# A ViT tower in fp32 on one core: the attention's mask is added by VectorE as it reads the scores, not by an identity product into each score bank

## The chip, the core and the metric

The kernel runs on one core of a Trainium2 chip. Its engines are TensorE (PE, the matrix engine; PEld in the rows is its weight load), VectorE (DVE), ScalarE (ACT), GpSimd (POOL) and SyncE (SP, which issues DMAs). Each runs its own program in order and waits for others on semaphores. Matrix products go from SBUF into PSUM; VectorE and ScalarE read PSUM. The metric is the device time of one execution in microseconds, lower is better; the time of a kernel is the median of its runs.

## What is computed

64 images of 96x96 pixels become 37 tokens each (36 patches and a class token) of 256 features. Then come four residual layers: attention, a sparse feed-forward layer with one expert a token, a Mamba-2 mixer, and a sparse feed-forward layer with two experts a token. The change touches the attention:

```python
HEADS, HEAD_DIM = 16, 64
q = (x @ Wq).reshape(N, S, HEADS, HEAD_DIM).transpose(0, 2, 1, 3)   # k and v likewise
scale = 1.0 / np.sqrt(HEAD_DIM)
logits = jnp.einsum('nhid,nhjd->nhij', q, k) * scale
causal = 1000000000.0 * (jnp.tril(jnp.ones((S, S))) - 1.0)
attn = jax.nn.softmax(logits + causal[None, None, :, :], axis=-1)
out = jnp.einsum('nhij,nhjd->nhid', attn, v)
return out.transpose(0, 2, 1, 3).reshape(N, S, HEADS * HEAD_DIM) @ Wo + bo
```

The output is compared with this reference in fp32.

## The kernel before

The 64 images are worked in 22 tiles (NT) of three images: 111 token rows (TT), one tile's scores being 111x111 for each of 16 heads. The additive mask is 0 where query and key lie in the same image and the key is not later, and -8e9 elsewhere. So it covers both causality and the other two images of the tile. It is the same for all tiles and heads. `mask_f32` holds it four times side by side (111x444), fp32, loaded in the stage before; `mask` is its bf16 copy, made once by VectorE at the start of the stage (line 679).

The layers are stages with a barrier between them. The attention stage runs from about 100 to 500 us of the profiled span. Every engine runs a loop over steps t, 0 to 26, and at each step does a hand-written list of pieces, each for the tile t minus a lag (`run` with its list of pairs of lag and function). The order of these lists is the order of the work on each engine. TensorE's list at step t:

- `values(0)`, tile t-2, into psP
- `output`, tile t-4: 24 products with Wo into psO
- `turn(0)`: transposes of four heads of P, tile t-3, into psT; `values(1)`, tile t-2; `turn(1)`, tile t-3
- `scores(0)`, tile t-2: the scores of 8 heads into half 0 of psS (lines 568 to 583)
- `turn(2)`, `mix(0)` (P times V into psO), `turn(3)`, all tile t-3
- `scores(1)`, tile t-2, into half 1 of psS; `mix(1)`, tile t-3
- `queries_keys`, for even t below NT only, for tiles t and t+1 together: 8 units of 12 products into psP

psS has two halves, each of two banks; psO is one bank, which mix(0), mix(1) and output use in turn. `mix(1)` waits until VectorE has taken the rest of mix(0) out of it (`oT_rest`), and `output` waits for the same of mix(1).

VectorE's list at step t: `add` (bias and residual, tile t-4), `shift(0)` (t-2), `rest(0)` (t-3), `shift(1)` (t-2), `rest(1)` (t-3), `scale(0)`, `scale(1)` (t-2), and the moments of tile t-5. `shift` reduces the maximum of each row of scores (top, line 687) and subtracts it into s (line 691). ScalarE then takes the exponential of s (line 669), and `scale` sums, inverts and multiplies (lines 701 to 705). `rest` forms oTl, what is lost when psO is rounded into oTh (line 714). Behind a wait on its engine everything in the list waits too.

In `scores` each bank first gets the mask by a product of the bf16 identity and `mask` (line 573), which sets the bank, and the q and k products add to it (line 580). TensorE waits there on `shifted`, that is until VectorE has read the same half of the tile before for the second time.

Of the kernel before, what the change touches and what calls it, by code (L numbers as in the profile page):

```python
# [13 lines left out]
ALU = mybir.AluOpType  # L14
# [3 lines left out]
BF16 = mybir.dt.bfloat16  # L18
# [4 lines left out]
TT = PER * TOK  # L23
# [45 lines left out]
def reused(eng, sem, i, depth, per=1, extra=0):  # L69

    if isinstance(i, int) and i < depth:
        return
    eng.wait_ge(sem, (i - depth + 1) * per + extra)
# [379 lines left out]
def attention(g, weights, split):  # L453

    nc, a, sb, pb, sem, h, xT, ident = (g[k] for k in ("nc", "a", "sb", "pb", "sem", "h", "xT", "ident"))
    identb = g["identb"]
    U = 4
    with ExitStack() as c:
        bo, mask_f32 = (weights[n] for n in ("bo", "mask_f32"))
        mask = sb("mask", [128, 4 * TT], BF16, c=c)  # L460
        xh, xl = (sb(n, [128, 2, KD, 2 * TT], F32R, c=c) for n in ("xh", "xl"))
        qk = sb("qk", [128, 2, 2 * KI, 2 * TT], c=c)
        v = sb("v", [128, 2, INNER], c=c)
        s = sb("s", [128, 2, HEADS, TT], c=c)
# [5 lines left out]
        psS = pb("psS", [128, 2, 2, 512], c=c)  # L470
# [2 lines left out]
        psO = pb("psO", [128, 512], c=c)  # L473
        xh_done = sem("xh_done", c)
        xl_done = sem("xl_done", c)
        mask_done = sem("mask_done", c)
        proj_filled = sem("proj_filled", c)
        proj_freed = sem("proj_freed", c)
        scores_done = sem("scores_done", c)
# [1 line left out]
        shifted = sem("shifted", c)  # L481
# [4 lines left out]
        pT_filled = sem("pT_filled", c)  # L486
# [11 lines left out]
        def v_unit(i, k, n):  # L498
            if k % 2 == 0:
                return i * 6 + 8 + n  # L500
            return i * 6 + 12 + n - (8 if isinstance(i, int) and i == NT - 1 else 0)
# [19 lines left out]

        @block.tensor
        def _(pe):
            weights.wait(pe)
            pe.wait_ge(mask_done, 1)

            pe.wait_ge(split.low_done, len(Split.NAMES))

            def free_unit(u):
                if not (isinstance(u, int) and u < 2):  # L530
                    pe.wait_ge(proj_freed, u - 1)

            def product(out, lhs, rhs, chunks=KD):

                for kc in range(chunks):
                    (lh, ll), (rh, rl) = lhs(kc), rhs(kc)
                    for n, (p, q) in enumerate(((lh, rh), (lh, rl), (ll, rh))):
                        mm = nc.tensor.matmul(out, p, q, start=kc + n == 0, stop=kc == chunks - 1 and n == 2)  # L538
                return mm

            def values(n):
                def fn(i, k):

                    free_unit(v_unit(i, k, n))
                    at = slice((k % 2) * TT, (k % 2 + 1) * TT)
                    product(psP[0:TT, n % 2, :],
                            lambda kc: [x[:, (k // 2) % 2, kc, at] for x in (xh, xl)],
                            lambda kc: [w["Wv"][:, kc, n * 512:(n + 1) * 512] for w in (split.high, split.low)])\
                        .then_inc(proj_filled, 1)
                return fn  # L550

            def queries_keys(t, k):
                if k % 2:
                    return
                pe.wait_ge(xh_done, t + 2)
                pe.wait_ge(xl_done, t + 2)
                for n in range(8):
                    free_unit(qk_unit(t, n))
                    for half in range(2):
                        ch = 2 * n + half  # L560
                        w = Split.NAMES[ch // KI]
                        at = slice((ch % KI) * 128, (ch % KI + 1) * 128)
                        mm = product(psP[:, n % 2, half * 2 * TT:(half + 1) * 2 * TT],
                                     lambda kc: [m[w][:, kc, at] for m in (split.high, split.low)],
                                     lambda kc: [x[:, (k // 2) % 2, kc, :] for x in (xh, xl)])
                    mm.then_inc(proj_filled, 1)

            def scores(hf):
                def fn(i, k):
                    pe.wait_ge(proj_freed, qk_unit(i if k % 2 == 0 else i - 1, 7) + 1)  # L570
                    reused(pe, shifted, i, 1, 2, hf - 1)
                    for p in range(2):
                        nc.tensor.matmul(psS[0:TT, hf, p, 0:4 * TT], identb[0:TT, 0:TT], mask[0:TT, :],
                                         start=True, stop=False)
                    for j in range(4):
                        ch = hf * 4 + j
                        for p in range(2):
                            q = qk[64 * p:64 * p + 64, (k // 2) % 2, ch, (k % 2) * TT:(k % 2 + 1) * TT]
                            kk = qk[64 * p:64 * p + 64, (k // 2) % 2, KI + ch, (k % 2) * TT:(k % 2 + 1) * TT]
                            mm = nc.tensor.matmul(psS[0:TT, hf, p, j * TT:(j + 1) * TT], q, kk,  # L580
                                                  start=False, stop=j == 3)
                    mm.then_inc(scores_done, 1)
                return fn

            def turn(q):
                def fn(i, k):
                    pe.wait_ge(prob_done, i * 2 + q // 2 + 1)
                    if q or not isinstance(i, int) or i:
                        pe.wait_ge(pT_kept, i * 4 + q)
                    for j in range(4):  # L590
                        mm = nc.tensor.transpose(psT[0:TT, j * TT:(j + 1) * TT], s[0:TT, k % 2, 4 * q + j, :],  # L591
                                                 ident[0:TT, 0:TT])
                    mm.then_inc(pT_filled, 1)
                return fn

            def mix(hf):
                def fn(i, k):
                    pe.wait_ge(pT_kept, i * 4 + 2 * hf + 2)
                    if hf == 0:
                        pe.wait_ge(proj_freed, v_unit(i, k, 1) + 1)  # L600
                        reused(pe, h_done, i, 1)
                    else:
                        pe.wait_ge(oT_rest, i * 2 + 1)
                    for j in range(4):
                        for p in range(2):
                            head = 2 * (4 * hf + j) + p
                            mm = nc.tensor.matmul(psO[64 * p:64 * p + 64, j * TT:(j + 1) * TT],
                                                  v[0:TT, k % 2, head * HD:(head + 1) * HD],
                                                  pT[0:TT, 8 * hf + 4 * p + j, :], start=True, stop=True)
                    mm.then_inc(oT_filled, 1)  # L610
                return fn

            def output(i, k):
                pe.wait_ge(oT_rest, i * 2 + 2)
                product(psO[0:TT, 0:D], lambda ch: [o[:, k % 2, ch, :] for o in (oTh, oTl)],
                        lambda ch: [w["Wo"][:, ch, :] for w in (split.high, split.low)], KI).then_inc(wo_done, 1)

            run(pe, NT, U, [(2, values(0)), (4, output), (3, turn(0)), (2, values(1)), (3, turn(1)), (2, scores(0)),
                            (3, turn(2)), (3, mix(0)), (3, turn(3)), (2, scores(1)), (3, mix(1)),
                            (0, queries_keys)])  # L620
# [55 lines left out]
        @block.vector  # L676
        def _(dve):
            weights.wait(dve)
            nc.vector.tensor_copy(mask[0:TT, :], mask_f32[0:TT, :]).then_inc(mask_done, 1)

            def shift(hf):
                def fn(i, k):
                    dve.wait_ge(scores_done, i * 2 + hf + 1)
                    reused(dve, shifted, i, 1, 2, hf - 1)
                    src = psS[0:TT, hf, :, 0:4 * TT].rearrange("q p (j t) -> q p j t", j=4)
                    tv = top[0:TT, hf, 0:8]
                    nc.vector.tensor_reduce(tv.rearrange("q (p j) -> q p j", p=2), src, AX.X, ALU.max)\  # L687
                        .then_inc(top_done, 1)
                    dve.wait_ge(top_done, i * 2 + hf + 1)
                    reused(dve, pT_filled, i, 2, 4, 0)  # L690
                    nc.vector.tensor_tensor(
                        s[0:TT, k % 2, 8 * hf:8 * hf + 8, :].rearrange("q (p j) t -> q p j t", p=2), src,
                        tv.rearrange("q (p j) -> q p j", p=2).unsqueeze(3).broadcast_to([TT, 2, 4, TT]),
                        ALU.subtract).then_inc(shifted, 1)
                return fn
# [1372 lines left out]
```

## Time and profile before

| | us |
|---|---|
| median of 3 runs | 1621.91 |
| lowest and highest | 1621.36, 1624.66 |
| the profiled execution | 1627.26 |
| its span in the profile | 1625.5 |
| TensorE busy | 1333.5 |
| VectorE busy | 945.2 |
| ScalarE busy | 790.5 |
| GpSimd busy | 450.4 |

The busy times belong to the profiled execution. Engines run side by side, so they add up to more than the span. A matmul's duration in the rows overlaps with the next one's: matmuls are pipelined, and the spacing of their starts tells what one costs. The granted clock (PEclk) is that of TensorE as a share of 2.4 GHz.

### The profile page before, as it was taken

Reading aid. Unit: us, or ns where it says so; the run is one execution under the profiler, and the core shown is the slowest. Engines: PE = TensorE matmul, PEld = TensorE weight load, DVE = VectorE, ACT = ScalarE, POOL = GpSimd, SP = SyncE. Lnnn points to the kernel's source line nnn. Section 1 sums busy time; section 2 is a strip of 40 time slices with the busy share of each in tenths; the row PEclk is TensorE's granted clock in tenths of the full one; section 3 lists DMA queues with packets and bytes.
Section 4 is the critical chain, followed back from the end, with each engine's and each line's share of the span. In section 5 each row is a group of like instructions: output and inputs, shape, how many; then the busy total and the mean of one; then the engine's idle time right before and its main releaser. Section 6 shows DMA issues by size and latency. Waiting matters only on the chain. (4 is left out here: it accounts for less than half of the span.)

```text
span 1625.5 us, 31292 instructions
## 1 busy us (share of the span) xinstructions
PE 1333.5 (82%) x10198; PEld 1182.4 (73%) x10198; DVE 945.2 (58%) x1516; ACT 790.5 (49%) x1558; POOL 450.4 (28%) x507
## 2 busy tenths in 40 slices
PE   7789999999995469998347888988863699999990
PEld 5578888888874469998335656666562599999990
DVE  3535566666574735555664667767557355555555
ACT  0224444444441148776354444444331477777770
POOL 1310000000003212221344657666420122222214
PEclk9889999999995579999568999989986699999995
DMA  7300000000002153432300000000010512241227
GB/s 238 102 1 2 1 1 1 1 0 0 0 1 75 42 195 133 158 94 81 83 0 1 1 0 1 1 1 1 1 47 16 188 37 94 93 148 38 90 88 183
DMA packets 44627, 91.01 MB, mean 56 GB/s; under 512 B 10748, under 2 KB 31001, under 8 KB 39944
## 3 DMA queue, kind: packets, MB, share of 16 engines
q1 hardware_dynamic: 32656, 66.46, 12.8%
q0 software_dynamic: 6720, 18.36, 3.6%
q10 hardware_dynamic: 5176, 5.24, 1.0%
q8 instruction: 42, 0.69, 0.2%
q14 instruction: 33, 0.27, 0.1%
HBM read 189.51 MB, written 16.60 MB: 127 GB/s over the span
## 5 line engine op out<-in xcount | busy, mean ns | idle before, releaser
L1878 PE MATMUL ffn_ps<-ffn_xbT,ffn_w 128*128 128x128 f32 x2240 | 266.6, 278 | 1.1 <-DMA ffn_bias<-in_b 1.1
L1878 PEld LDWEIGHTS ffn_ps<-ffn_xbT,ffn_w 128*128 128x128 f32 x2240 | 260.7, 195 | 1.5 <-issue 1.5
L1914 ACT ACTIVATE ffn_hid<-ffn_ps,ffn_bias 128x128 f32<-128x128 f32 x560 | 159.8, 369 | 90.9 <-PE ffn_ps L1878 90.9
L1944 DVE TENSOR_TENSOR ffn_hid_low<-ffn_hid,ffn_hid_high 128x1024 fp32r<-128x1024 f32 x70 | 85.8, 1225 | 202.8 <-ACT ffn_hid_high L1920 202.8
L1949 DVE TENSOR_TENSOR ffn_w_low<-ffn_w,ffn_w_high 128x2048 fp32r<-128x2048 f32 x70 | 160.5, 2293 | 38.3 <-ACT ffn_w_high L1926 38.3
L1891 PE MATMUL ffn_ps<-ffn_w_high,ffn_hid_high 128*128 128x256 f32 x560 | 166.6, 297 | 12.7 <-issue 6.7
L1786 POOL DMA_INDIRECT ffn_y_rows<-ffn_yb,ffn_target x70 | 69.3, 990 | 340.2 <-DVE ffn_yb L1938 340.2
L1891 PE MATMUL ffn_ps<-ffn_w_low,ffn_hid_high 128*128 128x256 f32 x560 | 159.9, 286 | 0.0
L1891 PE MATMUL ffn_ps<-ffn_w_high,ffn_hid_low 128*128 128x256 f32 x560 | 159.9, 285 | 0.0
L1926 ACT ACTIVATE ffn_w_high<-ffn_w 128x2048 fp32r<-128x2048 f32 x70 | 133.1, 1901 | 0.2 <-DMA ffn_w<-in_W 0.2
L1891 PEld LDWEIGHTS ffn_ps<-ffn_w_high,ffn_hid_high 128*128 128x128 f32 x560 | 108.9, 194 | 18.7 <-issue 18.7
L1891 PEld LDWEIGHTS ffn_ps<-ffn_w_low,ffn_hid_high 128*128 128x128 f32 x560 | 109.2, 195 | 0.0
L1891 PEld LDWEIGHTS ffn_ps<-ffn_w_high,ffn_hid_low 128*128 128x128 f32 x560 | 108.9, 194 | 0.0
L1777 POOL DMA_INDIRECT ffn_xb<-ffn_x_rows,ffn_source x70 | 68.3, 976 | 144.0 <-POOLq L96 103.0
L687 DVE TENSOR_REDUCE top<-psS 111x8 f32<-111x888 f32 x44 | 47.6, 1083 | 76.0 <-PE psS L580 76.0
L515 POOL CAST xh<-xT 128x444 fp32r (+1 forms) x11 | 6.1, 554 | 306.6 <-PE psP L538 304.3
L651 ACT ACTIVATE pT<-psT 111x444 f32<-111x444 f32 x88 | 47.5, 540 | 85.1 <-PE psT L591 84.8
L640 ACT ACTIVATE qk<-psP 128x444 f32<-128x444 f32 x88 | 47.7, 542 | 62.1 <-PE psP L538 60.9
L1920 ACT ACTIVATE ffn_hid_high<-ffn_hid 128x1024 fp32r<-128x1024 f32 x70 | 74.1, 1059 | 2.2
L402 PE MATMUL psE<-tok_wT,patches 128*111 128x256 f32 x264 | 63.9, 396 | 12.8 <-DMA patches<-in_patchesT 11.5
L291 PE MATMUL ln_psT<-ident,ln_xn 111*128 111x111 f32 x132 | 30.8, 326 | 50.0 <-DVE ln_xn L281 40.5
L1472 DVE SCALAR_TENSOR_TENSOR m_xbc<-m_raw,conv_w,m_xbc 128x444 f32<-128x444 f32 (+1 forms) x108 | 65.2, 675 | 5.5 <-ACT m_xbc L1385 5.5
(259 smaller groups left out, 3383.6 us busy)
## 6 DMA issues: line engine op xcount, KB each, us to landing
ffn_w<-in_W SPq DMA_DIRECT2D x140, 1024.0 KB
ffn_bias<-in_b SPq DMA_DIRECT2D x70, 128.0 KB
patches<-in_patchesT SPq DMA_DIRECT2D x22, 333.0 KB
ffn_yg<-ffn_y_rows SPq DMA_DIRECT2D x21, 288.0 KB, 5.3
ffn_x_rows<-xr SPq DMA_DIRECT2D x22, 111.0 KB
ffn_x_rows<-ln_xn SPq DMA_DIRECT2D x22, 111.0 KB
out<-h SPq DMA_DIRECT2D x7, 288.0 KB
ffn_xb<-ffn_x_rows,ffn_source POOLq DMA_INDIRECT x70, 2.9
```

Source lines behind the costliest of these rows:

```text
L402: mm = nc.tensor.matmul(psE[0:TT, k % 2, 0:D], patches[:, k, kc, :], wT[:, kc, :], start=kc == 0, stop=kc == KP - 1)
L640: nc.scalar.activation(qk[:, (k // 2) % 2, 2 * n:2 * n + 2, :], psP[:, n % 2, 0:4 * TT].rearrange("p (c t) -> p c t", c=2), ACT.Copy).then ...
L1472: nc.vector.scalar_tensor_tensor(out=dst, in0=raw[:, ch, 0:images, tap:tap + TOK], scalar=conv_w[:, ch, tap:tap + 1], in1=dst, op0=ALU.mul ...
L1777: pool.indirect_dma_start(xb[:, b % 2, j, :], None, self.x_rows, bass.IndirectOffsetOnAxis(ap=self.source[:, at:at + 1], axis=0))\
L1786: pool.indirect_dma_start(self.y_rows, bass.IndirectOffsetOnAxis(ap=self.target[:, at:at + 1], axis=0), yb[:, d % 2, j, :], None).then_inc ...
L1878: mm = nc.tensor.matmul(ps1[:, (s * NU + u) % 4, q * BLOCK:(q + 1) * BLOCK], w1[:, s, kc, f * 128:(f + 1) * 128], xbT[:, s, kc, :], start= ...
L1891: mm = nc.tensor.matmul(ps2[:, (s * SUB + j) % 2, 0:D], x[:, s, f, j * 128:(j + 1) * 128], w[:, s, f, :], start=f + m == 0, stop=f == KF - ...
L1914: ins = nc.scalar.activation(hid[:, f, :], ps1[:, (s * NU + u) % 4, q * BLOCK:(q + 1) * BLOCK], ACT.Silu, bias=bias1[:, s, f:f + 1])
L1920: nc.scalar.activation(hidh[:, s, :, :], hid[:, :, :], ACT.Copy).then_inc(hid_high, 1)
L1926: nc.scalar.activation(w2h[:, s, :, :], w2[:, s, :, :], ACT.Copy).then_inc(w2_high, 1)
L1944: nc.vector.tensor_tensor(hidl[:, k % 2, :, :], hid[:, :, :], hidh[:, k % 2, :, :].bitcast(F32), ALU.subtract).then_inc(hid_low, 1)
L1949: nc.vector.tensor_tensor(w2l[:, k % 2, :, :], w2[:, k % 2, :, :], w2h[:, k % 2, :, :].bitcast(F32), ALU.subtract).then_inc(w2_low, 1)
```

## The change

The identity products are gone. VectorE adds `mask_f32` as it reads the scores from PSUM and writes the sum into s; the maximum is then taken over s, and the subtraction is made in s, in place. A score product now sets its columns (`start=True, stop=True`). TensorE's wait for a free half of psS is on the new semaphore `masked`, which the add raises, and no longer on `shifted`. VectorE waits on `masked` between the add and the reduction. Its wait for s to be free (`pT_filled`) stands ahead of the add. The bf16 copy of the mask is gone, and with it TensorE's wait for that and for the two loads of `weights`; VectorE still waits for those.

```diff
--- before.py
+++ after.py
@@ -457,7 +457,6 @@
     U = 4
     with ExitStack() as c:
         bo, mask_f32 = (weights[n] for n in ("bo", "mask_f32"))
-        mask = sb("mask", [128, 4 * TT], BF16, c=c)
         xh, xl = (sb(n, [128, 2, KD, 2 * TT], F32R, c=c) for n in ("xh", "xl"))
         qk = sb("qk", [128, 2, 2 * KI, 2 * TT], c=c)
         v = sb("v", [128, 2, INNER], c=c)
@@ -473,7 +472,7 @@
         psO = pb("psO", [128, 512], c=c)
         xh_done = sem("xh_done", c)
         xl_done = sem("xl_done", c)
-        mask_done = sem("mask_done", c)
+        masked = sem("masked", c)
         proj_filled = sem("proj_filled", c)
         proj_freed = sem("proj_freed", c)
         scores_done = sem("scores_done", c)
@@ -521,9 +520,6 @@
 
         @block.tensor
         def _(pe):
-            weights.wait(pe)
-            pe.wait_ge(mask_done, 1)
-
             pe.wait_ge(split.low_done, len(Split.NAMES))
 
             def free_unit(u):
@@ -568,17 +564,14 @@
             def scores(hf):
                 def fn(i, k):
                     pe.wait_ge(proj_freed, qk_unit(i if k % 2 == 0 else i - 1, 7) + 1)
-                    reused(pe, shifted, i, 1, 2, hf - 1)
-                    for p in range(2):
-                        nc.tensor.matmul(psS[0:TT, hf, p, 0:4 * TT], identb[0:TT, 0:TT], mask[0:TT, :],
-                                         start=True, stop=False)
+                    reused(pe, masked, i, 1, 2, hf - 1)
                     for j in range(4):
                         ch = hf * 4 + j
                         for p in range(2):
                             q = qk[64 * p:64 * p + 64, (k // 2) % 2, ch, (k % 2) * TT:(k % 2 + 1) * TT]
                             kk = qk[64 * p:64 * p + 64, (k // 2) % 2, KI + ch, (k % 2) * TT:(k % 2 + 1) * TT]
                             mm = nc.tensor.matmul(psS[0:TT, hf, p, j * TT:(j + 1) * TT], q, kk,
-                                                  start=False, stop=j == 3)
+                                                  start=True, stop=True)
                     mm.then_inc(scores_done, 1)
                 return fn
 
@@ -676,20 +669,23 @@
         @block.vector
         def _(dve):
             weights.wait(dve)
-            nc.vector.tensor_copy(mask[0:TT, :], mask_f32[0:TT, :]).then_inc(mask_done, 1)
 
             def shift(hf):
                 def fn(i, k):
                     dve.wait_ge(scores_done, i * 2 + hf + 1)
-                    reused(dve, shifted, i, 1, 2, hf - 1)
-                    src = psS[0:TT, hf, :, 0:4 * TT].rearrange("q p (j t) -> q p j t", j=4)
+                    reused(dve, pT_filled, i, 2, 4, 0)
+                    src = s[0:TT, k % 2, 8 * hf:8 * hf + 8, :].rearrange("q (p j) t -> q p j t", p=2)
+                    nc.vector.tensor_tensor(
+                        src, psS[0:TT, hf, :, 0:4 * TT].rearrange("q p (j t) -> q p j t", j=4),
+                        mask_f32[0:TT, :].rearrange("q (j t) -> q j t", j=4).unsqueeze(1)
+                        .broadcast_to([TT, 2, 4, TT]), ALU.add).then_inc(masked, 1)
+                    dve.wait_ge(masked, i * 2 + hf + 1)
                     tv = top[0:TT, hf, 0:8]
                     nc.vector.tensor_reduce(tv.rearrange("q (p j) -> q p j", p=2), src, AX.X, ALU.max)\
                         .then_inc(top_done, 1)
                     dve.wait_ge(top_done, i * 2 + hf + 1)
-                    reused(dve, pT_filled, i, 2, 4, 0)
                     nc.vector.tensor_tensor(
-                        s[0:TT, k % 2, 8 * hf:8 * hf + 8, :].rearrange("q (p j) t -> q p j t", p=2), src,
+                        src, src,
                         tv.rearrange("q (p j) -> q p j", p=2).unsqueeze(3).broadcast_to([TT, 2, 4, TT]),
                         ALU.subtract).then_inc(shifted, 1)
                 return fn
```

VectorE's order in a step of the attention stage; psS holds scores, s the scores in SBUF, oTl belongs to `rest`. Before:

```order
L687 TENSOR_REDUCE top<-psS 111x8
L691 TENSOR_TENSOR s<-psS,top 111x888
L714 TENSOR_TENSOR oTl<-psO,oTh 128x444
L687 TENSOR_REDUCE top<-psS 111x8
L691 TENSOR_TENSOR s<-psS,top 111x888
L714 TENSOR_TENSOR oTl<-psO,oTh 128x444
L701 TENSOR_REDUCE total<-s 111x8
```

The same place now:

```order
L678 TENSOR_TENSOR s<-psS,mask_f 111x888
L684 TENSOR_REDUCE top<-s 111x8
L687 TENSOR_TENSOR s<-s,top 111x888
L710 TENSOR_TENSOR oTl<-psO,oTh 128x444
L678 TENSOR_TENSOR s<-psS,mask_f 111x888
L684 TENSOR_REDUCE top<-s 111x8
L687 TENSOR_TENSOR s<-s,top 111x888
L710 TENSOR_TENSOR oTl<-psO,oTh 128x444
L697 TENSOR_REDUCE total<-s 111x8
```

One pass more stands ahead of each oTl, and reduction and subtraction read s.

TensorE's order from turn(1) to mix(1) of a step (psT: transposes, psS: scores, psO from pT and v: mix). Before:

```order
L591 MATMUL psT<-ident,s 111x111 x4
L573 MATMUL psS<-mask,identb 111x444 x2
L580 MATMUL psS<-qk 111x111 x8
L591 MATMUL psT<-ident,s 111x111 x4
L607 MATMUL psO<-pT,v 64x111 x8
L591 MATMUL psT<-ident,s 111x111 x4
L573 MATMUL psS<-mask,identb 111x444 x2
L580 MATMUL psS<-qk 111x111 x8
L607 MATMUL psO<-pT,v 64x111 x8
```

And now:

```order
L584 MATMUL psT<-ident,s 111x111 x4
L573 MATMUL psS<-qk 111x111 x8
L584 MATMUL psT<-ident,s 111x111 x4
L600 MATMUL psO<-pT,v 64x111 x8
L584 MATMUL psT<-ident,s 111x111 x4
L573 MATMUL psS<-qk 111x111 x8
L600 MATMUL psO<-pT,v 64x111 x8
```

The pair ahead of each group of scores is gone, and nothing else has changed its place.

## Rows read from the trace of the kernel before

**Rows 1.** The page, busy time, share of the span and instructions.

```profile
PE 1333.5 (82%) x10198; PEld 1182.4 (73%) x10198; DVE 945.2 (58%) x1516; ACT 790.5 (49%) x1558; POOL 450.4 (28%) x507
```

**Rows 2.** Busy time by stretch: PE, PEld, DVE, ACT, POOL (instructions), PEclk, DMA, GB/s.

```profile
300.00:400.00 100.00, 98.94 (x945) 86.19 (x945) 62.35 (x85) 45.03 (x78) 4.73 (x6) 1.00 0.00 0
```

**Rows 3.** Waits, 100 to 500 us: who waits for whom, total us, times, longest.

```profile
DVE top L687 <- PE psS L580: 76.0, 43, 19.4
...
PE psO L538 <- DVE oTl L714: 7.1, 13, 1.9
```

**Rows 4.** Groups, 200 to 400 us: busy us, mean ns | idle before.

```profile
L687 DVE TENSOR_REDUCE top<-psS 111x8 f32<-111x888 f32 x24 | 26.0, 1083 | 30.6 <-PE psS L580 30.6
L691 DVE TENSOR_TENSOR s<-psS,top 111x888 f32<-111x888 f32 x24 | 26.0, 1083 | 1.7
...
L701 DVE TENSOR_REDUCE total<-s 111x8 f32<-111x888 f32 x23 | 24.6, 1071 | 14.0 <-ACT s L669 14.0
...
L714 DVE TENSOR_TENSOR oTl<-psO,oTh 128x444 fp32r<-128x444 f32 x24 | 14.6, 610 | 0.0
...
L573 PE MATMUL psS<-mask,identb 111*111 111x444 bf16 x46 | 12.4, 351 | 0.0
```

**Rows 5.** TensorE in order of time: start, length in us, [idle before].

```profile
306.26 0.55 PE L591 MATMUL psT<-ident,s 111*111 111x111 f32 x4
306.64 0.54 PE L573 MATMUL psS<-mask,identb 111*111 111x444 bf16 x2
307.11 1.03 PE L580 MATMUL psS<-qk 64*111 64x111 f32 x16
308.08 0.64 PE L591 MATMUL psT<-ident,s 111*111 111x111 f32 x4
308.65 0.99 PE L607 MATMUL psO<-pT,v 111*64 111x111 f32 x16
...
311.47 0.99 PE L607 MATMUL psO<-pT,v 111*64 111x111 f32 x16
...
314.37 0.37 PE L538 MATMUL psO<-Wo_high,oTh 128*111 128x256 f32 x1 [0.35 <-DVE oTl L714]
...
320.89 0.64 PE L591 MATMUL psT<-ident,s 111*111 111x111 f32 x4
...
324.29 0.99 PE L607 MATMUL psO<-pT,v 111*64 111x111 f32 x16
...
343.84 0.64 PE L591 MATMUL psT<-ident,s 111*111 111x111 f32 x4
```

**Rows 6.** VectorE in order of time.

```profile
308.28 1.08 DVE L687 TENSOR_REDUCE top<-psS 111x8 f32<-111x888 f32 x1 [3.11 <-PE psS L580]
309.49 1.08 DVE L691 TENSOR_TENSOR s<-psS,top 111x888 f32<-111x888 f32 x1
310.49 0.61 DVE L714 TENSOR_TENSOR oTl<-psO,oTh 128x444 fp32r<-128x444 f32 x1
311.59 1.08 DVE L687 TENSOR_REDUCE top<-psS 111x8 f32<-111x888 f32 x1 [0.49 <-PE psS L580]
312.71 1.08 DVE L691 TENSOR_TENSOR s<-psS,top 111x888 f32<-111x888 f32 x1
313.71 0.61 DVE L714 TENSOR_TENSOR oTl<-psO,oTh 128x444 fp32r<-128x444 f32 x1
314.24 1.07 DVE L701 TENSOR_REDUCE total<-s 111x8 f32<-111x888 f32 x1
...
319.70 0.42 DVE L722 TENSOR_TENSOR h<-h,psO 111x256 f32 x1
```

**Rows 7.** Busy time by stretch, columns as in rows 2.

```profile
490.00:500.00 10.00, 8.07 (x48) 7.19 (x45) 1.90 (x4) 1.62 (x3) 0.00 (x0) 0.51 0.00 0
1000.00:1010.00 10.00, 8.04 (x48) 6.10 (x46) 5.31 (x8) 5.13 (x10) 7.19 (x10) 1.00 0.01 2
```

## Prediction

> **What bounds the kernel now.** The change touches only the attention stage, so the chain of work that ended last, which runs through the last stage, says nothing about it. I read four views of that stage. First the busy time by stretch: between 300 and 400 us the matrix engine (TensorE, PE in the rows) is busy 98.94 of 100 us and VectorE (DVE) 62.35 [rows 2]. Over the whole span the shares are 82% and 58% [rows 1]. That invites the reading "VectorE has room for one more pass". Second, who waits for whom from 100 to 500 us [rows 3]: VectorE waits 76.0 us for scores, so on average it does have room; but TensorE already waits 13 times for VectorE's oTl (7.1 us). The third and fourth views, the instructions of TensorE and of VectorE in order of time, show why, and the forecast rests on them.
>
> The steps alternate. An even step holds the query and key products, an odd one does not. I put time zero of a step at the end of its first half of scores, which is the start of the transposes that follow them. In the odd step zero is 308.08, in the even one 320.89, in the next odd one 343.84 [rows 5]. So a short interval is 12.81 us, and a long one 22.95.
>
> In a short interval VectorE runs [rows 6], counted from zero: reduce 0.20, subtract 1.41, oTl of the first half 2.41 to 3.02 (it lasts 0.61 [rows 4]), second reduce 3.51, second subtract 4.63, oTl of the second half 5.63 to 6.24. TensorE stands right behind [rows 5]: the second mix (P times V into psO) starts at 3.39 and needs the first oTl, since both halves share psO; the output product starts at 6.29 and needs the second oTl. The first of these has about 0.3 us of slack. The second is already late: 0.05 us lie between the end of oTl (314.32) and the product (314.37), whose row shows 0.35 us of waiting. In VectorE's program oTl stands behind the work on the scores of the same half. Whatever the change adds to that work moves both oTl.
>
> **What the change removes.** 88 identity products, two ahead of each of 44 score groups [rows 4]. By their starts a pair takes 0.47 us (306.64 to 307.11 [rows 5]). Not all of this need come back, since the row shows what a switch to 64-row operands costs only together with it. The interval from the transposes through the pair to the scores is 0.85 (306.26 to 307.11); another switch from transposes to such products took 0.57 (308.08 to 308.65), which would leave a gain of 0.28. I take the middle, 0.38, and keep 0.28 and 0.47 as ends. Were nothing else moved, the gain would be 44 x 0.38 = 16.7 us. The cast of the mask (once, on VectorE) and TensorE's wait for it go too; the cast starts long before the first scores, and I price both at nothing.
>
> **What it adds.** Per half, one VectorE pass over 111x888 elements, from PSUM and a broadcast mask into s, and a wait by VectorE on its own result. The nearest row for its duration is the subtract, also PSUM in and s out, 1083 ns. That second operand is small, but a full second operand adds nothing: oTl reads two whole tensors of 444 elements and takes 610 ns, so (1083 - 610) / 444 = 1.07 ns an element, the same slope [rows 4]. The step from one dependent pass to the next is 1.12 us (311.59 to 312.71) or 1.21 us (308.28 to 309.49) [rows 6]. I take 1.12 for the new one and keep 1.21 as the upper end. 44 such passes are 48 us of VectorE time; only their place matters.
>
> Now reduce and subtract read s instead of PSUM. The reduce over s of the softmax sum takes 1071 ns against 1083 [rows 4], and the scale over s takes 1083, as the subtract from PSUM does. So nothing comes back here. The Trainium skill, "VectorE: DVE Perf Modes", section "Rules for kernel authors", advises copying PSUM to SBUF first where many operations follow, and its errata table (same page) gives a fixed term of 120 cycles from PSUM and 58 from SBUF. By that, two passes would each be 65 ns shorter, and my estimate of the sum would fall by 33 halves x 0.13 = 4 us; the rows show 12 ns at most for one of them, and I go by the rows.
>
> **The new order of a short interval**, by the same steps. VectorE: mask add 0.20, reduce 1.32, subtract 2.53, first oTl 3.53 to 4.14. TensorE would be ready for the second mix at 3.39 - 0.38 = 3.01, and starts it at 4.19: a new wait of 1.2 us. The second mask add follows 0.53 behind the start of oTl (as 314.24 follows 313.71), at 4.06; its scores have been ready since about 3.1. Reduce 5.18, subtract 6.30, second oTl 7.30 to 7.91. Output product 7.96, against 6.29: **1.67 us later**. TensorE is ready for it before that, at most 4.19 + (314.37 - 311.47) = 7.09. Of 2 x 1.12 = 2.24 us of new passes, 0.57 are absorbed by VectorE's old idle time ahead of the second reduce. From output to the next zero it was 12.81 - 6.29 = 6.52, and is now 6.52 - 0.38 = 6.14. The short interval becomes 14.10: **+1.29 us**.
>
> Does VectorE itself keep up? From the second oTl's start (313.71) to the end of the last piece of the step (319.70 + 0.42) it was 6.41, so VectorE is free at 7.30 + 6.41 = 13.71, and the next scores stand ready at 14.10. There is 0.4 us left, so it is not the bound of the whole step, but nearly.
>
> **A long interval.** The second mix starts at 4.19 where it stood at 3.40 (324.29 - 320.89), so +0.79; the query and key products behind it cover the second oTl (7.91 at the latest, and they last to beyond 15). The first pair of the next step is gone: -0.38. **+0.41 us.** Queued behind the waiting mix is all of TensorE's program, so the delay is passed on in full.
>
> **The sum.** There are 22 tiles, with scores in steps 2 to 23. Between them lie 11 short intervals (odd steps 3 to 21, and step 22, which has no query products any more), 9 long ones (4 to 20), and one from step 2 to 3, where no earlier tile waits: it only loses three pairs, step 2's two and the first of step 3, -1.14. Behind the last scores the output product is again 1.67 later. 11 x 1.29 + 9 x 0.41 - 1.14 + 1.67 = 14.2 + 3.7 + 0.5 = **+18.4 us**. Counted the other way: 16.7 are saved and 35.1 are lost in waits. The profiled execution took 1627.26 us with a span of 1625.5; it would be 1645.7. The median of the runs is 1621.91, 5.35 lower, and gives **1640.3 us**, 1.1% slower.
>
> **The ends.** The added pass at 1.21 instead of 1.12: 12 x 0.18 + 9 x 0.09 = +3.0. The saving of a pair at 0.47 or 0.28: 23 x 0.09 = -2.1 or 23 x 0.10 = +2.3. So 16.3 to 23.7, or 1638 to 1646. A restart of TensorE after 21 new waits, at up to 0.1 each, adds 2. The runs of before spread over 3.3 us, and stages behind may shift by as much.
>
> **Rivals.** (1) *VectorE's room is real, and the kernel gets faster.* For it speak 62 us of 100 and the 76.0 us of waiting for scores. It is true if the second mix does not have to wait for the first oTl; the point that decides is 0.3 us of slack against 1.12 of added work. It would give 1621.9 - 16.7 = 1605. Against it: the second oTl is late already in 13 places. 6%. A half-way case, where TensorE's new waits about equal its saving (within 0.2%), 4%.
> (2) *TensorE's clock falls.* The granted clock is 1.00 (2.4 GHz) through this stage [rows 2], and no stretch between 100 and 480 us has waits such as the short interval will have, twice some 1.2 us within 5. At the end of the stage, where the last tiles leave TensorE waiting between groups, the clock granted from 490 to 500 us was 0.51, the lower level (1.2 GHz); in the later stage it worked with waits between and had 1.00 (1000 to 1010 us) [rows 7]. A matmul took 8.07 / 48 = 0.168 us in the one and 98.94 / 945 = 0.105 in the stage. If the fall lasts through the 24 output and 12 value products of each of 11 short steps, it adds 36 x 0.063 x 11 = 25 us: 1665. 8%. The Trainium skill, "TensorE: Matmul & The Clock Gate", section "A second HAM failure mode: psum-queue depth-cycling", tells of a kernel whose small idle times between groups made the clock swing between its two levels; by that rule this rival would hold, and the row of 1000 to 1010 us speaks against it.
> (3) *VectorE becomes the bound of the short step* if the dependent steps are longer than taken by more than the 0.4 us left. Each further 0.1 us costs 12 x 0.1 = 1.2 us. It lies within the range and I count it with the forecast, which has 82%.
>
> **Numbers.** The range of 8 in 10 is 1633 to 1652: the ends above, widened for the spread of runs, the restarts and the stages behind; the two rivals of 1605 and 1665 lie outside. A measurement tells 0.2% (3.2 us) from no change. Slower 0.90 (forecast and clock), same 0.04, faster 0.06.
>
> **What would show it.** TensorE's row for the mix gets a wait for oTl in about 21 places, near 1.2 us each; the wait of the output product for oTl rises to over 1 us in 12. The short interval is 14.1 us, the long one 23.4. VectorE's busy time grows by 47 us and that of the identity products is gone. The add takes 1.08 us and the reduce over s the same. If the mix does not wait, rival 1 holds; if output products lie 0.2 us apart, rival 2. If the add's duration differs from 1.08 by x, the time differs by about 33x; that would be the first step to doubt.

## The result, and the profile after

| | before | changed |
|---|---|---|
| median of 4 runs each, us | 1623.29 | 1644.63 |
| lowest to highest | 1621.36 to 1628.97 | 1642.62 to 1647.16 |
| ratio | | 1.0119 (95%: 1.0093 to 1.0145) |
| profiled execution, us (span) | 1627.26 (1625.5) | 1644.42 (1642.6) |

The changed kernel is 1.2% slower; 1.1% slower was forecast, 1640.3 us, with 1633 to 1652 as the range.

The page of the changed kernel: TensorE has lost 20 us of work, VectorE has gained 46, as against [rows 1].

```profile
PE 1313.5 (80%) x10110; PEld 1173.9 (71%) x10110; DVE 990.8 (60%) x1559; ACT 789.8 (48%) x1558; POOL 451.7 (28%) x507
```

The same stretch of the attention stage as in [rows 2], columns as there:

```profile
300.00:400.00 100.00, 91.17 (x867) 82.01 (x866) 67.42 (x88) 43.77 (x75) 4.72 (x6) 1.00 0.00 0
```

TensorE was busy 98.94 us there and is now busy 91.17. Its clock is still at 1.00, so what it has lost is waiting, not speed. The waits of the changed kernel from 100 to 516 us, for [rows 3] (who waits for whom: total us, times, longest):

```profile
PE psO L600 <- DVE oTl L710: 23.3, 22, 1.1
...
PE psO L534 <- DVE oTl L710: 16.0, 13, 2.7
...
PE psP L534 <- ACT qk L633: 1.2, 1, 1.2
```

The first row is the second mix: it never waited for oTl before and now does so 22 times, 1.06 us each. The second is the output product, 7.1 us before. The third is a wait that the forecast did not have; it comes up below.

The groups, 200 to 400 us, for [rows 4]: the new pass (L678), the reduction and the subtraction that now read s, and oTl.

```profile
L687 DVE TENSOR_TENSOR s<-s,top 111x888 f32<-111x888 f32 x22 | 23.8, 1083 | 0.8
...
L684 DVE TENSOR_REDUCE top<-s 111x8 f32<-111x888 f32 x22 | 23.7, 1078 | 0.8
L678 DVE TENSOR_TENSOR s<-psS,mask_f 111x888 f32<-111x888 f32 x22 | 23.7, 1078 | 19.3 <-PE psS L573 19.3
...
L710 DVE TENSOR_TENSOR oTl<-psO,oTh 128x444 fp32r<-128x444 f32 x22 | 13.5, 613 | 0.0
```

TensorE in order of time in a short interval, for [rows 5]; its zero is 315.40, the next one 329.40.

```profile
313.95 0.55 PE L584 MATMUL psT<-ident,s 111*111 111x111 f32 x4
314.44 1.03 PE L573 MATMUL psS<-qk 64*111 64x111 f32 x16
315.40 0.64 PE L584 MATMUL psT<-ident,s 111*111 111x111 f32 x4
...
319.60 0.99 PE L600 MATMUL psO<-pT,v 111*64 111x111 f32 x16 [1.11 <-DVE oTl L710]
...
323.26 0.37 PE L534 MATMUL psO<-Wo_high,oTh 128*111 128x256 f32 x1 [1.09 <-DVE oTl L710]
...
329.40 0.64 PE L584 MATMUL psT<-ident,s 111*111 111x111 f32 x4
```

VectorE at the same place, for [rows 6]:

```profile
315.61 1.08 DVE L678 TENSOR_TENSOR s<-psS,mask_f 111x888 f32<-111x888 f32 x1 [2.76 <-PE psS L573]
316.73 1.08 DVE L684 TENSOR_REDUCE top<-s 111x8 f32<-111x888 f32 x1
317.84 1.08 DVE L687 TENSOR_TENSOR s<-s,top 111x888 f32<-111x888 f32 x1
318.84 0.61 DVE L710 TENSOR_TENSOR oTl<-psO,oTh 128x444 fp32r<-128x444 f32 x1
319.37 1.07 DVE L678 TENSOR_TENSOR s<-psS,mask_f 111x888 f32<-111x888 f32 x1
320.48 1.08 DVE L684 TENSOR_REDUCE top<-s 111x8 f32<-111x888 f32 x1
321.59 1.08 DVE L687 TENSOR_TENSOR s<-s,top 111x888 f32<-111x888 f32 x1
322.59 0.61 DVE L710 TENSOR_TENSOR oTl<-psO,oTh 128x444 fp32r<-128x444 f32 x1
...
329.61 1.08 DVE L678 TENSOR_TENSOR s<-psS,mask_f 111x888 f32<-111x888 f32 x1 [0.61 <-PE psS L573]
```

Seven passes run without a gap of idle time from the first mask add to the second oTl, and TensorE stops twice for them. The mix starts 4.20 us from zero (3.39 before), the output product 7.86 (6.29 before). The interval is 14.00 (12.81 before).

Where the 17.1 us of span went, each stretch taken from the order of time in both traces:

| stretch | before | changed | difference | forecast |
|---|---|---|---|---|
| up to the last value product ahead of the first scores | 110.41 | 109.99 | -0.4 | 0 |
| from there to the first zero of an odd step (129.34; 129.01) | 18.93 | 19.02 | +0.1 | -1.1 |
| 11 short intervals | 140.89 | 153.58 | +12.7 | +14.2 |
| 9 long intervals | 206.47 | 210.32 | +3.9 | +3.7 |
| last zero to the output product behind it | 6.29 | 7.76 | +1.5 | +1.7 |
| from there to the next stage's first pass (502.32; 518.08) | 19.33 | 17.41 | -1.9 | 0 |
| all later stages | 1123.2 | 1124.5 | +1.3 | 0 |

The loss is made where it was forecast, in the short intervals above all.

### The profile page after: what moved, and what is told of

Same layout as the page of the kernel before. It is cut to its first block and busy times, and to the rows that moved or that the text cites. A ratio compares the mean times of both kernels' runs of the same rounds, so it can differ in the third digit from the quotient of the medians.

```text
span 1642.6 us, 31117 instructions
## 1 busy us (share of the span) xinstructions
PE 1313.5 (80%) x10110; PEld 1173.9 (71%) x10110; DVE 990.8 (60%) x1559; ACT 789.8 (48%) x1558; POOL 451.7 (28%) x507
## 5 line engine op out<-in xcount | busy, mean ns | idle before, releaser
L1887 PEld LDWEIGHTS ffn_ps<-ffn_w_high,ffn_hid_high 128*128 128x128 f32 x560 | 109.4, 195 | 18.4 <-issue 18.4
L678 DVE TENSOR_TENSOR s<-psS,mask_f 111x888 f32<-111x888 f32 x44 | 47.4, 1078 | 57.3 <-PE psS L573 57.3
```

Of the source, the lines that this page charges most:

```text
L1887: mm = nc.tensor.matmul(ps2[:, (s * SUB + j) % 2, 0:D], x[:, s, f, j * 128:(j + 1) * 128], w[:, s, f, :], start=f + m == 0, stop=f == KF - ...
```

## The experiments

The theory (O in the expectations): TensorE loses because oTl stands behind the work on the scores in VectorE's list, so each pass added there moves the second mix and the output product. The rivals: VectorE's busy time as such (C), or something that has nothing to do with the pass (R). All kernels were compared with the kernel before on the same chip. Besides the ratio, the intervals between zeros are a sharp measure: within a kernel those between about 250 and 450 us repeat to some 0.03 us, and it is these that are given (the steps ahead of them and the last ones can differ; in the changed kernel they are 0.09 shorter).

**The removal alone.** No mask at all.

```diff
-                    for p in range(2):
-                        nc.tensor.matmul(psS[0:TT, hf, p, 0:4 * TT], identb[0:TT, 0:TT], mask[0:TT, :],
-                                         start=True, stop=False)
...
-                                                  start=False, stop=j == 3)
+                                                  start=True, stop=True)
```

> The kernel before without its 88 identity products and without any mask (the attention is unmasked, the only part left out). It prices the removal alone. Theory O (order: the second oTl of a step stands in VectorE's program behind the work on the scores, and TensorE waits for it): a pair of identity products costs 0.36 us, but in the 11 short intervals the output product is already held by the second oTl, so only the pair ahead of the first scores comes back there; in the 9 long ones the second mix starts at 3.07 instead of 3.39. Sum 11 x 0.36 + 9 x 0.69 + 1.1 = 11 us less than before. Plain count (every pair comes back): 44 x 0.36 = 16 us less. Rival C (VectorE's busy time as such sets the short step): no gain in the short intervals at all, about 7 us less.

Measured: 1609.8 us against 1626.4, ratio 0.9895 (0.9864 to 0.9925), which is 17 us less; the short interval is 12.06, the long one 22.35. So the removal gives back what the plain count says. O's 11 us were too few, and C's 7 were further off. Where O was worked out wrongly is seen in VectorE's order of time at zero 298.82:

```profile
299.03 1.08 DVE L684 TENSOR_REDUCE top<-psS 111x8 f32<-111x888 f32 x1 [2.73 <-PE psS L577]
...
301.97 1.08 DVE L684 TENSOR_REDUCE top<-psS 111x8 f32<-111x888 f32 x1
303.08 1.08 DVE L688 TENSOR_TENSOR s<-psS,top 111x888 f32<-111x888 f32 x1
304.08 0.61 DVE L711 TENSOR_TENSOR oTl<-psO,oTh 128x444 fp32r<-128x444 f32 x1
```

The second reduction starts 3.15 from zero instead of 3.51 and the second oTl ends at 5.87 instead of 6.24. Before, VectorE waited 0.49 us for these scores [rows 6], so scores that come 0.36 earlier move its chain 0.36 earlier, and the output product with it (5.92 instead of 6.29). A pair ahead of the second half of the scores is on the path too, by way of VectorE. In the changed kernel this does not happen, since VectorE has no idle time left there.

**The pass alone.** The changed kernel with the identity products put back.

```diff
+                    for p in range(2):
+                        nc.tensor.matmul(psS[0:TT, hf, p, 0:4 * TT], identb[0:TT, 0:TT], mask[0:TT, :],
+                                         start=True, stop=False)
...
-                                                  start=True, stop=True)
+                                                  start=False, stop=j == 3)
...
+            nc.vector.tensor_copy(mask[0:TT, :], mask_f32[0:TT, :]).then_inc(mask_done, 1)
```

> The changed kernel with the identity products kept beside the new pass (the mask is added twice, which changes no probability). It prices the pass alone, against before. Theory O: output product at 7.86 from the zero of a short step instead of 6.29, second mix at 4.20 instead of 3.39: 12 x 1.57 + 9 x 0.81 = 26 us more than before. Rival R (VectorE has room for the pass; the loss comes from somewhere else, such as the score products writing their columns without a bank set before): about 0.

Measured: 1651.6 us, ratio 1.0157 (1.0127 to 1.0187), 25 us more. The mix starts at 4.20 and the output product at 7.86, as expected, and R falls: the pass itself is the cost. TensorE in its order of time, at zero 319.59:

```profile
323.80 0.99 PE L606 MATMUL psO<-pT,v 111*64 111x111 f32 x16 [0.73 <-DVE oTl L717]
327.45 0.37 PE L537 MATMUL psO<-Wo_high,oTh 128*111 128x256 f32 x1 [1.09 <-DVE oTl L717]
```

The places are those of the changed kernel, although TensorE does more work ahead of them; its wait for the mix is 0.73 instead of 1.11, shorter by the identity pair. In the changed kernel the pair ahead of the second scores thus gives back nothing at all: its 0.36 us turn into waiting. The short interval is 14.37 here and 14.00 in the changed kernel, and what is between them is only the other pair.

**The order, with the pass kept.** The changed kernel, each oTl ahead of the subtraction of its half; the same instructions on every engine. `subtract` is the last instruction of `shift` with its wait, as a piece of its own.

```diff
-            run(dve, NT, U, [(4, add), (2, shift(0)), (3, rest(0)), (2, shift(1)), (3, rest(1)), (2, scale(0)), (2, scale(1)),
+            run(dve, NT, U, [(4, add), (2, shift(0)), (3, rest(0)), (2, subtract(0)), (2, shift(1)), (3, rest(1)), (2, subtract(1)), (2, scale(0)), (2, scale(1)),
```

> The changed kernel with each oTl moved ahead of the subtraction of its half in VectorE's list; the same instructions on every engine. Theory O: first oTl ends at 2.94, so the second mix does not wait; the second ends at 6.58, output product at 6.63 instead of 7.86. Then VectorE, free at 13.4, is itself 0.4 us late for the next scores. Sum against before: 9 pairs of steps at -0.4, the rest about 0: 4 us less than before, 25 us less than the changed kernel. Rival C (the busy time of VectorE as such is the cause): the same passes cost the same, so as the changed kernel, 21 us more than before.

Measured: 1627.3 us against 1626.4, ratio 1.0014 (0.9996 to 1.0031). The whole loss is gone, which decides between O and C: VectorE does the same passes as in the changed kernel (busy 987.1 us here, 990.8 there). It did not fall below the kernel before, as O had it by 4 us. The mix starts at 3.08 and the output product at 6.61, as expected (no wait, and 6.63). The equal times are a sum of two differences: the long interval is 22.27 instead of 22.95, the short one 13.34 instead of 12.81, where the sum had left it as it was. TensorE has a new wait there; its zero is 307.09:

```profile
313.70 0.37 PE L534 MATMUL psO<-Wo_high,oTh 128*111 128x256 f32 x1 [0.97 <-DVE oTl L716]
317.11 0.64 PE L584 MATMUL psT<-ident,s 111*111 111x111 f32 x4 [0.33 <-DVE s L707]
```

The transposes of the next step wait for `scale`, the next thing in VectorE's list. What is moved ahead of a subtraction moves the exponential, the sum and the scaling behind it.

**The order alone.** The kernel before, its second oTl ahead of the second subtraction.

```diff
-            run(dve, NT, U, [(4, add), (2, shift(0)), (3, rest(0)), (2, shift(1)), (3, rest(1)), (2, scale(0)), (2, scale(1)),
+            run(dve, NT, U, [(4, add), (2, shift(0)), (2, subtract(0)), (3, rest(0)), (2, shift(1)), (3, rest(1)), (2, subtract(1)), (2, scale(0)), (2, scale(1)),
```

> The kernel before with its second oTl moved ahead of the second subtraction; the mask stays with TensorE. Theory O: the wait of the output product (0.5 us by the starts) goes in 11 short steps and 0.66 in the last: 6 us less than before. Rival C: no change.

Measured: ratio 1.0000 (0.9985 to 1.0015), no change. O said 6 us less and C no change, so the time alone speaks for C; the places show another reason. The wait that O spoke of is gone: the output product starts at 5.78. But the short interval is 12.77, and 12.81 before. In its place, at zero 307.57:

```profile
316.65 0.64 PE L591 MATMUL psT<-ident,s 111*111 111x111 f32 x4 [0.32 <-DVE s L711]
```

and on VectorE

```profile
312.57 0.62 DVE L720 TENSOR_TENSOR oTl<-psO,oTh 128x444 fp32r<-128x444 f32 x1 [0.41 <-ACT oTh L660]
...
315.44 1.08 DVE L711 TENSOR_TENSOR s<-s,inv 111x888 f32<-111x888 f32 x1
```

The same scaling in the kernel before, whose zero is 308.08:

```profile
315.57 1.08 DVE L705 TENSOR_TENSOR s<-s,inv 111x888 f32<-111x888 f32 x1
```

oTl now comes so early that it waits 0.41 us for ScalarE's oTh, and everything behind it, `scale` included, is held for that time: the first scaling ends 8.95 from zero, where it ended at 8.57. The transposes that need it start at 9.08; they started at 9.20, and without the wait of the output product alone would have started at about 8.7. So the kernel before had a second limit half a microsecond behind the first, and the move itself has brought that one 0.38 later. The transposes behind the new wait also take 0.41 us by the starts (0.32 before), and so 0.04 us is left of the gain in a short interval.

**The first half only** is masked by VectorE, the second by identity products. TensorE's part of the edit is shown, with a cut marked by dots; VectorE has the new pass for that half alone.

```diff
-                    reused(pe, shifted, i, 1, 2, hf - 1)
-                    for p in range(2):
-                        nc.tensor.matmul(psS[0:TT, hf, p, 0:4 * TT], identb[0:TT, 0:TT], mask[0:TT, :],
-                                         start=True, stop=False)
+                    by_dve = hf == 0
+                    if by_dve:
+                        reused(pe, masked, i, 1)
+                    else:
+                        reused(pe, shifted, i, 1, 2, hf - 1)
+                        for p in range(2):
+                            nc.tensor.matmul(psS[0:TT, hf, p, 0:4 * TT], identb[0:TT, 0:TT], mask[0:TT, :],
+                                             start=True, stop=False)
...
-                                                  start=False, stop=j == 3)
+                                                  start=by_dve, stop=by_dve or j == 3)
```

> Only the first half of each step's scores is masked by VectorE, the second half by identity products as before. Theory O: the second mix waits as in the changed kernel (start at 4.20 from zero), the output product starts at 6.85 instead of 6.29. Short intervals +0.20, long ones +0.45, step 2 to 3 -0.72, last output +0.56: 6 us more than before. A plain halving of the change's effect would give 10 us more.

**The second half only** (`by_dve = hf == 1`).

> Only the second half is masked by VectorE. Theory O: the second mix does not wait by more than 0.05 us (start at 3.07), the output product starts at 7.04 instead of 6.29. Short +0.75, long -0.33, last +0.75: 6 us more than before, but all of it in the short steps, and the waits of the second mix stay away. A plain halving of the effect gives 10 us more, with waits at both places.

Measured: ratios 1.0048 (1.0031 to 1.0065) and 1.0038 (1.0018 to 1.0057), by these 8 and 6 us more. For the first half the time alone does not tell O's 6 us from a plain halving's 10; the places do. They are those of O, except that the output product of the first half comes at 6.75 and not at 6.85, so that its short interval grows by 0.07 and not by 0.20:

| | mix | output product | short | long |
|---|---|---|---|---|
| before | 3.39 | 6.29 | 12.81 | 22.95 |
| first half | 4.20 | 6.75 | 12.88 | 23.38 |
| second half | 3.08 | 7.04 | 13.55 | 22.63 |
| both (the change) | 4.20 | 7.86 | 14.00 | 23.40 |

The pass of the first half costs at the mix, in long intervals as in short ones. That of the second costs at the output product, in short ones alone.

**The first half only, and each oTl ahead of its subtraction.** The list of the third experiment on the kernel of the fifth.

> The first half is masked by VectorE, the second by identity products, and each oTl stands ahead of the subtraction of its half. Theory O: neither the second mix (start 3.39, ready) nor the output product (5.78 instead of 6.29) waits for VectorE; the identity pair ahead of the first scores is gone. Short intervals -0.87, long -0.36, the ends -1.4: 14 us less than before. Rival C (only VectorE's busy time counts): as with the first half alone, 6 us more.

Measured: 1619.8 us against 1625.4, ratio 0.9964 (0.9947 to 0.9981). It is 6 us below the kernel before, and not 14. Neither the mix (3.40) nor the output product (5.78) waits; the long interval is 22.58, as expected, and the short one 12.40 instead of 11.94. The rest is the same wait as above, at zero 304.29:

```profile
313.38 0.64 PE L596 MATMUL psT<-ident,s 111*111 111x111 f32 x4 [0.32 <-DVE s L724]
```

**The pass twice.** The changed kernel with a second pass, s to s.

```diff
+                    nc.vector.tensor_tensor(
+                        src, src, mask_f32[0:TT, :].rearrange("q (j t) -> q j t", j=4).unsqueeze(1)
+                        .broadcast_to([TT, 2, 4, TT]), ALU.add).then_inc(again, 1)
+                    dve.wait_ge(again, i * 2 + hf + 1)
```

> The changed kernel with a second pass of the same length per half (the mask is added again, s to s, which changes no probability). Theory O: each further pass moves both oTl by its 1.12 us: second mix at 5.32 from zero, output product at 10.1, short intervals 16.2 (+3.4 against before), long ones 24.5 (+1.6), the first step with scores +1.2, last output +3.7: with the faster end of the stage some 55 us more than before, ratio 1.034. Rival (the cost of the first pass was mainly the loss of an idle time of VectorE that is now used up, or a fixed cost of the new kind of pass): either more than 55, as VectorE becomes the bound of every step (48 us of passes on top of the changed kernel's 20: 68), or about as the changed kernel.

Measured: 1718.9 us against 1626.8, ratio 1.0576 (1.0524 to 1.0627), 92 us and not 55. The places are where O has them: the mix at 5.32, the output product at 10.10. The intervals are not: 16.88 and 27.50 instead of 16.2 and 24.5. The rival that gave more than 55, VectorE as the bound of every step, is not the reason, for VectorE still idles ahead of the next mask add:

```profile
368.71 1.08 DVE L679 TENSOR_TENSOR s<-psS,mask_f 111x888 f32<-111x888 f32 x1 [1.25 <-PE psS L574]
```

The busy time by stretch around zero 351.62 (columns as in [rows 2]) and TensorE's row in it:

```profile
353.00:355.00 2.00, 1.72 (x24) 1.32 (x20) 1.97 (x2) 1.08 (x2) 0.00 (x0) 1.00 0.00 0
355.00:357.00 2.00, 0.06 (x2) 0.09 (x3) 1.97 (x4) 0.00 (x0) 0.00 (x0) 0.83 0.00 0
357.00:359.00 2.00, 2.00 (x17) 1.73 (x18) 1.93 (x3) 0.28 (x1) 0.00 (x0) 0.50 0.00 0
359.00:361.00 2.00, 2.00 (x6) 1.28 (x5) 1.97 (x2) 1.10 (x2) 0.00 (x0) 0.50 0.00 0
361.00:363.00 2.00, 1.80 (x8) 1.28 (x7) 1.93 (x5) 1.43 (x2) 0.00 (x0) 0.50 0.00 0
363.00:365.00 2.00, 2.00 (x18) 2.00 (x18) 1.99 (x2) 0.00 (x0) 0.00 (x0) 0.96 0.00 0
```

```profile
356.94 1.75 PE L601 MATMUL psO<-pT,v 111*64 111x111 f32 x16 [2.22 <-DVE oTl L715]
```

While TensorE waits 2.22 us for oTl, the granted clock goes from 1.00 (2.4 GHz) to 0.50 (1.2 GHz), and comes back after about 7 us. This is rival 2 of the forecast. In a long interval the stretch from the mix to the next zero takes 27.50 - 5.32 = 22.18 us instead of 23.40 - 4.20 = 19.20; in a short one, from the output product on, 6.78 instead of 6.14. That makes 9 x 2.98 + 11 x 0.64 = 34 us for the clock, and 92 - 34 = 58 for all the rest, beside O's 55. (In these 58 lies also the end of the stage, where the clock was low in this kernel as in the one before.) The waits of 1.1 us in the changed kernel did not do this.

## Why the prediction was right, and where it was off

- **What bounds the stage**: right. VectorE's 62% did not tell; the small slack at the mix and the second oTl that was already late did. The slack was taken as 0.3 us; with the 0.15 us that the mix starts behind oTl (below) it was 0.2. Rival 1 (1605 us) is refuted by the 22 new waits.
- **The removal, 0.38 us a pair**: 0.36. From the transposes to the scores it is now 0.49 (313.95 to 314.44), and was 0.85.
- **The added pass**: 1078 ns, taken as 1083. The step from it to the reduction is 1.12, as taken, but the next one, to the subtraction, is 1.11, where the sum kept the 1.21 of [rows 6]. So the first oTl ended at 4.05, not 4.14. The mix nevertheless started at 4.20 (4.19 was forecast), because TensorE needed 0.15 us from the end of oTl to the mix and not the 0.05 taken from the output product's row: two misses that cancel there. At the output product they do not: 7.86 instead of 7.96, so the short interval came out at 14.00 instead of 14.10, and at 13.91 in the early steps. With 11 of them this is 1.5 us.
- **Reading s instead of PSUM**: 1078 against 1083 ns for the reduction, 1083 both times for the subtraction. By the Trainium skill's fixed terms ("VectorE: DVE Perf Modes", "The TRN2 errata": 120 cycles from PSUM, 58 from SBUF, at 0.96 GHz) each would be 65 ns shorter, as an estimate; the trace does not agree.
- **VectorE keeps up**: right, with little left. Ahead of the next mask add in the changed kernel it idled 0.61 us (the row at 329.61), where 0.4 and the 0.2 from zero to its start had been worked out.
- **Step 2 to 3, -1.14**: this term failed; the stretch took 0.1 us more. The account said that this step "only loses three pairs". In it both halves of scores follow each other and the products for queries and keys come right behind; ScalarE's exponential stands ahead of its copies of those products, and waits for the subtraction, which is now later. At the start of the stage, ScalarE and then TensorE in order of time:

```profile
114.82 0.94 ACT L662 ACTIVATE s<-s 111x888 f32<-111x888 f32 x1 [3.80 <-DVE s L687]
```

```profile
116.25 0.37 PE L534 MATMUL psP<-xh,Wq_high 128*128 128x222 f32 x1 [1.25 <-ACT qk L633]
```

  ScalarE waited 2.99 us there before and 3.80 now, and TensorE, which did not wait, waits 1.25. It is one place of one step, but the sort of place that the forecast looked for only between TensorE and VectorE.
- **The end of the stage**, priced at nothing, gave 1.9 us back: the last 24 products with Wo ran at the lower clock in the kernel before and took 5.2 us, and now take 3.1; instead part of those right behind the last scores did (4.6 us, 3.1 before). The later stages took 1.3 us more. These two and the 0.4 at the start leave -1.0 us. With +1.2 for the step 2 to 3 and -1.5 for the short intervals, that 18.4 is so near to the 17.1 of the spans is in part luck: single terms were off by up to 1.9 us, and the sum by 1.3.
- **Rival 2, the clock**: did not come about in the steps of the changed kernel, and did with waits twice as long. Only behind its last scores, where TensorE waits 2.67 us for oTl, did its clock fall, for 3.4 us (granted 0.83, 0.50 and 0.81 in the three stretches of 2 us from 500 us on). The Trainium skill tells of small idle times between groups of products that make the clock swing ("TensorE: Matmul & The Clock Gate", "A second HAM failure mode: psum-queue depth-cycling"); the experiment with two passes agrees, and the waits of 1.1 us in the changed kernel do not.
- **"The time differs by about 33x"** for an add of another duration: right for the places. With the second pass the mix stands 1.12 us later than in the changed kernel and the output product 2.24, which with 9 long and 12 short ones is 37 us, as 33 x 1.12 is: VectorE's idle time is used up, and both further passes of a short step count in full. The clock comes on top.

## What to carry to other kernels

Before work is moved from a busy engine to one with room, find what is queued behind the place where it goes, and who waits for that: here 62% busy did not tell, and a few tenths of a us of slack at one wait decided. Write down for each such wait what it is late by, and also what would be late next; in another order the same passes cost here about what the removed products had (ratio 1.0014 with an interval that holds 1), and half of them in the better order gave the fastest kernel with the whole mask, 0.4% below the one before. And do the first and the last round of a pipeline by themselves: what stands next to what is different there.

## What the runs showed of the hardware

- A wait of 2.22 us in each step brought TensorE's granted clock from 1.00 to 0.50 for some 7 us each time; waits of 1.1 us, two in a short step, left it at 1.00 from 300 to 500 us, and so did one of 1.91 us in the kernel before (481.1 to 483.0, granted 1.00 up to 488). In the experiment with two passes the clock made 34 of the 92 us.
- TensorE starts a product 0.05 to 0.06 us behind the end of the VectorE pass it waits for in the case of the output product, and 0.15 us in that of the mix with its 64-column weights (322.59 + 0.61 to 323.26; 318.84 + 0.61 to 319.60). Which of their differences makes this is open.
- A VectorE pass over two fp32 operands of 111x888, one from PSUM and one a broadcast from SBUF, takes 1078 ns, as long as a reduction of one operand from SBUF.
